# Attention stage of an RWKV and MoE layer: the next chunk's LayerNorm and mix steps are issued one slot earlier on VectorE

**Profile.** How to read it: one execution, slowest core, us unless ns; L and a number is a source line. 1 busy time by engine, 2 the same in 40 slices (tenths; PEclk the granted TensorE clock), 3 DMA queues, 4 the chain that set the end, 5 groups by cost and what they waited for, 6 DMA issues and landing times.

```text
span 2844.2 us, 21499 instructions; the slowest of 8 cores (2827.4 to 2844.2 us)
## 1 busy us (share of the span) xinstructions
PE 1861.1 (65%) x7497; PEld 784.0 (28%) x7648; DVE 1278.9 (45%) x1772; ACT 326.9 (11%) x551; POOL 67.9 (2%) x88
## 2 busy tenths in 40 slices
PE   3415414325122678787887888878878888788787
PEld 1102202102010333333333333333333333333333
DVE  4475474574458541342442443433434424334244
ACT  0310210310310000101001001010010010010100
POOL 0000000000010000000000000000000000000000
PEclk8656757667566789998998989989889889889898
DMA  6502403304017000032131221321321213213202
GB/s 149 89 30 41 77 0 59 59 0 76 13 18 116 17 8 1 0 52 37 15 51 16 38 37 15 52 37 15 52 32 20 38 16 51 37 15 52 30 0 118
DMA packets 69306, 112.77 MB, mean 40 GB/s; under 512 B 2592, under 2 KB 37424, under 8 KB 68160
## 3 DMA queue, kind: packets, MB, share of 16 engines
q0 software_dynamic: 63856, 94.50, 21.5%
q1 hardware_dynamic: 5344, 16.91, 1.7%
HBM read 197.28 MB, written 8.52 MB: 72 GB/s over the span
## 4 chain that ended last, share of the span: by engine, by line
PE 53%; DVE 10%; issue 2%; ACT 1%; DVEq 0%; DMA 0%; ACTq 0%; POOLq 0%
PE pc L702 18%; PE pc L728 16%; PE pc L716 15%; DVE h L771 4%; DVE sg L770 4%; PE pc L667 2%; PE pc L686 1%; ACT sg L800 1%; PE pc L675 1%; DVE h L741 1%; DVE acc L744 1%; DVE acc L779 0%; DVE h L753 0%; DVEq L36 0%; DMA cb<-comb_dram 0%
## 5 line engine op out<-in xcount | busy, mean ns | idle before, releaser
L702 PE MATMUL pc<-ln2x,wsl 128*128 128x512 bf16 x1882 | 515.7, 437 | 194.7 <-ACT sg L800 190.1
L770 DVE TENSOR_TENSOR sg<-sg,pc 128x512 f32<-128x512 f32 x240 | 165.0, 687 | 822.1 <-PE pc L716 803.1
L728 PE MATMUL pc<-h,wsl 128*128 128x512 bf16 x1882 | 458.4, 404 | 103.7 <-DVE h L771 100.3
L716 PE MATMUL pc<-ln2x,wsl 128*128 128x512 bf16 x1881 | 425.1, 379 | 2.2
L779 DVE TENSOR_TENSOR acc<-acc,pc 128x512 f32<-128x512 f32 x480 | 330.2, 688 | 182.8 <-PE pc L728 144.2
L702 PEld LDWEIGHTS pc<-ln2x,wsl 128*128 128x128 bf16 x1920 | 206.4, 110 | 502.9 <-issue 341.5
L800 ACT ACTIVATE sg<-pc 128x512 f32<-128x512 f32 x240 | 143.3, 597 | 1522.2 <-PE pc L702 1016.0
L728 PEld LDWEIGHTS pc<-h,wsl 128*128 128x128 bf16 x1920 | 189.9, 102 | 372.1 <-issue 192.2
L369 PE MATMUL pb<-mx,wsla 128*128 128x512 bf16 x501 | 131.0, 426 | 241.8 <-DVE mx L225 214.4
L716 PEld LDWEIGHTS pc<-ln2x,wsl 128*128 128x128 bf16 x1920 | 187.6, 98 | 230.2
L771 DVE TENSOR_TENSOR h<-sg,cb 128x512 bf16<-128x512 f32 x240 | 166.1, 692 | 25.4 <-DVE sg L770 0.5
(11 more groups left out here) (121 smaller groups left out, 910.1 us busy)
## 6 DMA issues: line engine op xcount, KB each, us to landing
wsl<-gw POOLq DMA_DIRECT2D x15, 1024.0 KB, 9.4
wsl<-uw POOLq DMA_DIRECT2D x15, 1024.0 KB, 11.5
wsl<-dw POOLq DMA_DIRECT2D x15, 1024.0 KB, 10.0
acc<-x SPq DMA_DIRECT2D x4, 2048.0 KB, 23.6
wsla<-wk POOLq DMA_DIRECT2D x4, 2048.0 KB, 16.6
wsla<-wv POOLq DMA_DIRECT2D x4, 2048.0 KB, 18.6
wsla<-wr POOLq DMA_DIRECT2D x4, 2048.0 KB, 27.9
wsla<-wo POOLq DMA_DIRECT2D x4, 2048.0 KB, 16.6
```

Of the source, the lines that this page charges most:

```text
L702: inst = t.matmul(pc4[tc][:], slot_ap(3 * e)[:, kc, ocI * 128:(ocI + 1) * 128], ln2x[:, kc, 2 + tc * 512: 2 + (tc + 1) * 512], start=(kc = ...
L716: inst = t.matmul(pc4[4 + tc][:], slot_ap(3 * e + 1)[:, kc, ocI * 128:(ocI + 1) * 128], ln2x[:, kc, 2 + tc * 512: 2 + (tc + 1) * 512], sta ...
L728: inst = t.matmul(pc4[(oc % 2) * 4 + tc][:], slot_ap(3 * e + 2)[:, kcI, oc * 128:(oc + 1) * 128], h[:, kcI, tc * 512:(tc + 1) * 512], star ...
L770: VS.do(lambda sl=sl, tc=tc: v.tensor_tensor(sl[:], sl[:], pc4[4 + tc][:], OP.mult))
```

**Old kernel.**

| | before |
|---|---|
| time, median of 2 runs | 2848.48 us (2847.14 to 2849.82) |
| the profiled execution, its own time | 2846.01 us |
| span of the slowest core in the profile | 2844.2 us (eight cores 2827.4 to 2844.2) |
| busy: PE, DVE, ACT | 65%, 45%, 11% of the span |
| stretch 137 to 330 us: DVE, PE, ACT busy | 113.72, 74.89, 32.40 of 193 us |
| stretch 1200 to 2844 us: PE, DVE busy | 1345.76, 650.20 of 1644 us |

**Computes.**

```python
x = x + attn(layernorm(x))
x = x + ffn(layernorm(x))        # 15 experts, a shared expert, a router; not touched

def attn(x):
    xx = shift(x)                                   # previous token, 0 for the first
    xk = x * time_mix_k + xx * (1.0 - time_mix_k)   # xv and xr alike
    k, v, r = xk @ W_key.T, xv @ W_value.T, xr @ W_receptance.T
    w = -exp(time_decay)
    wkv = _wkv(w, time_first, k, v)                 # per channel, a recurrence over the tokens
    return (sigmoid(r) * wkv) @ W_output.T
```

**Patch.**

`pre_cast` of the next chunk moves ahead of the loop over the sub-blocks, straight behind the evacuation of the values. Each of the other three moves one slot earlier: `pre_maux` from behind `l` = 1 to behind `l` = 0, `pre_normk` from 2 to 1, `pre_mixv` from 3 to 2. Nothing is added or taken away, and the other engines' programs are the same.

```diff
                     VS.ms[f"v:vevac{s_}"] = VS.v
+                    if s_ + 1 < NSC:
+                        pre_cast(s_ + 1)
                     for l in range(4):
...
                         if s_ + 1 < NSC:
                             if l == 0:
-                                pre_cast(s_ + 1)
+                                pre_maux(s_ + 1)
                             elif l == 1:
-                                pre_maux(s_ + 1)
+                                pre_normk(s_ + 1)
                             elif l == 2:
-                                pre_normk(s_ + 1)
-                            else:
                                 pre_mixv(s_ + 1)
```

**After the run.** Change in run time: -1.2%.

| | before | after |
|---|---|---|
| time, median | 2847.12 us (6 runs) | 2816.82 us (7 runs) |
| ratio after / before, 95% interval | | 0.9881 [0.9851, 0.9911] |
| the profiled execution, its own time | 2846.01 us | 2816.84 us |
| span of the slowest core in the profile | 2844.2 us | 2815.3 us |
| busy: PE, DVE, ACT | 1861.1, 1278.9, 326.9 us | 1861.9, 1278.8, 327.5 us |

The kernel is 30 us faster by the medians (1.1%); the ratio is a little lower, and one of the runs before, of 2871.65 us, stands 22 us above the next. No engine does less work; what went is idle time. In some executions one half of the chip or all of it ran at a lower TensorE clock and took longer; all times and ratios here leave these out.

The account below looks back on a forecast made before the run. VectorE and ScalarE alternating up to the key evacuation were taken to bound the attention stage. A gain of 3 x 9.8 = 29 us, less 1 us for TensorE's clock, gave 2820 us, range 2808 to 2834.

Parts of the forecast that it names:

- the gap for 9.77 us per chunk: VectorE between sub-blocks 1 and 2: mean and variance leave it, 6.67 us of it idle; 29 us over three chunks.
- the cast and squares are free in the wait for the sigmoids: Sub-block 0: VectorE waits 21.59 us for ScalarE's sigmoids, so cast and squares placed there cost nothing.
- their old place, the gap behind it, stays 5.3 us long without them: Between sub-blocks 0 and 1: ScalarE's exponentials end the gap at 142.43 us whatever stands in it.
- the key product ends well before it is needed: TensorE, next chunk's keys: the product is done well before it is needed; no size given.
- what brings the key evacuation forward brings everything behind it forward: Chunk end: the evacuation opens output product, value weights and value product; it starts 9.8 us earlier for three chunks.
- 1 us off for TensorE's clock: Output product on TensorE: it follows a longer pause, for which 1 us in all is set against the gain.
- the strongest way to the other side: Output products at low clock throughout, 27.5 us instead of 16 to 19, some 31 us over three chunks: 2850 us.

**Why the prediction was right.**

The recurrence of a chunk runs on VectorE in four sub-blocks, numbered 0 to 3. A gap is the time on VectorE between the end of one and the start of the next; in it ScalarE makes the exponentials that the next one needs. At the end of the chunk VectorE evacuates the keys of the next chunk from PSUM, and TensorE and the weight transfer go on from there.

The main cause of the 30 us is the gap between sub-blocks 1 and 2. Before, it lasted 9.9 us: 3.2 us of mean and variance, then 6.67 us in which VectorE idled while ScalarE made first the root of the variance and then the exponentials. ScalarE's timeline of chunk 0 before the change:

```profile
164.74 0.58 ACT L311 ACTIVATE pb<-pb 128x512 f32<-128x512 f32 x1 [6.09 <-DVE pb L207]
165.41 0.58 ACT L312 ACTIVATE pb<-pb 128x512 f32<-128x512 f32 x1
166.08 1.06 ACT L319 ACTIVATE e_t<-k_sb 128x1024 f32<-128x1024 bf16 x1
167.23 3.85 ACT L321 ACTIVATE a_t<-k_sb,par_sb 128x128 f32<-128x128 bf16 x8
```

L311 and L312 are the root, which waits for the variance (L207); L319 and L321 are the exponentials. After the change the root is made before sub-block 1 ends, and the exponentials wait for nothing but that end:

```profile
160.00 0.58 ACT L311 ACTIVATE pb<-pb 128x512 f32<-128x512 f32 x1
160.67 0.58 ACT L312 ACTIVATE pb<-pb 128x512 f32<-128x512 f32 x1
162.78 1.06 ACT L319 ACTIVATE e_t<-k_sb 128x1024 f32<-128x1024 bf16 x1 [1.53 <-DVE sry L284]
```

Meanwhile VectorE does the normalization, work that had to be done anyway. The stretch from the end of sub-block 0 to the evacuation of the next keys is 89.49 us instead of 99.26 in the first chunk, 90.17 instead of 99.94 in the second and 89.84 instead of 99.22 in the third: 28.9 us together, of 30.3 measured (2847.12 to 2816.82 us).

- The prediction took the gap for 9.77 us per chunk, counted from the start of the mean, and three times that, 29 us, for the gain. Shown: 9.77, 9.77 and 9.38 us. It splits in two. With the cast, mean and variance alone moved, and the normalization and value mix in their old slots, the kernel took 2831.8 us against 2845.3, 13.5 us less: the gap shrank to the 5.32 us of bare exponentials, 4.6 us per chunk, since the root no longer stood ahead of them. The rest, 5.2 us per chunk, is that each of ScalarE's exponentials has VectorE work over it: with the value mix alone put back one gap of 5.32 us stood bare again, and the kernel took 2832.6 us, 12.7 us less than before instead of 30.
- It said that the cast and squares are free in the wait for the sigmoids in sub-block 0, and that their old place, the gap behind it, stays 5.3 us long without them. Shown: moved alone they brought nothing (ratio 1.0003 [0.9993, 1.0013]); the idle time went from 21.59 to about 16.7 us in one place, and from 0.53 to 5.33 us in the other. The gap behind sub-block 0 then gives room to the mean and variance. That is what the early cast is for: with it put back, the cast, the sums on TensorE and the mean and variance stood in a row for 14.1 us in this gap, and the kernel took 2840.9 and 2842.8 us in its two runs.
- It said that the key product ends well before it is needed. Shown: with normalization and value mix put back the key product started at 205.82 us, with the value mix alone put back at 181.40, and the output product behind it at 237.96 and 237.80.
- It said that what brings the key evacuation forward brings everything behind it forward. Shown: the lead was 8.5 us at the first evacuation of next keys, 18.9 at the second, 28.9 at the third, 29.7 at the second LayerNorm's first sums, and 28.9 at the end. In the profiled execution after the change the first product began 1.05 us later (52.85 us against 51.80), which is missing from each lead.
- It took 1 us off for TensorE's clock after a longer pause, and named as the strongest way to the other side that the output products would run at the low clock throughout, for 2850 us. The term of 1 us was off, and it is small. The output product of chunk 1 followed a pause of 17.18 us before and 35.53 us after, and took 16.12 and 15.84 us; over all four chunks the matmuls of this product were busy 66.3 us before and 65.5 after. The longer pause cost nothing. The waits for the value weights fell a little too, from 57.9 to 56.4 us in all, which may be chance.

The forecast was 2820 us and the time is 2816.82. Of the 3.2 us between them 1.4 are the starting point: the forecast was worked from 2848.48 us, and with more runs the kernel before came to 2847.12. The term for the clock is another 1; the rest is not told apart.

The Trainium skill, "Perfetto Trace Analysis", section "Optimization Strategy", advises to find the gaps on the engine in question, to see which semaphore releases each, and to make what it depends on start sooner. The trace agrees: the idle time of 6.67 us names ScalarE's exponentials as its releaser, and ScalarE's root ahead of them names VectorE's variance, which only VectorE's own order of work made late.

**What to carry to other kernels.**

Where two engines hand work to and fro in a loop, list the gaps of the one with the larger share. A gap costs the larger of the other's latency and the work put into it, as long as the other engine doesn't wait for that work; where it does, as for the variance here, the two add up (9.9 us instead of 5.3). Independent work belongs one piece to a gap, so that no gap is bare and none holds a chain that crosses to another engine; moving the head of the chain into a long wait earns nothing alone, yet it is what frees the slots behind it. A sum over the gaps on both sides of the change gave this result to a few microseconds.

**What the runs showed of the hardware.**

TensorE's loss after a pause did not grow with the pause. These are the weight loads (PEld, one for each matmul) that begin chunk 0's output product, before the change, after 14.46 us without a load:

```profile
242.74 0.14 PEld L369 LDWEIGHTS pb<-sry,wsla 128*128 128x128 bf16 x2 [14.46 <-issue]
243.15 0.15 PEld L369 LDWEIGHTS pb<-sry,wsla 128*128 128x128 bf16 x1 [0.28 <-issue]
243.58 0.15 PEld L369 LDWEIGHTS pb<-sry,wsla 128*128 128x128 bf16 x1 [0.28 <-issue]
```

and after the change, following 33.03 us:

```profile
234.21 0.14 PEld L369 LDWEIGHTS pb<-sry,wsla 128*128 128x128 bf16 x2 [33.03 <-issue]
234.63 0.15 PEld L369 LDWEIGHTS pb<-sry,wsla 128*128 128x128 bf16 x1 [0.28 <-issue]
235.05 0.15 PEld L369 LDWEIGHTS pb<-sry,wsla 128*128 128x128 bf16 x1 [0.28 <-issue]
```

Both start at one matmul in 0.43 us, the lower of TensorE's two levels, 1.2 GHz. The Trainium skill, "TensorE: Matmul & The Clock Gate", section "Wait — 56ns, not 53.3ns?", gives 426.7 ns from start to start at 512 columns and 1.2 GHz; the trace agrees. The granted clock over the whole output product was 0.72 of full speed before (242 to 262 us) and 0.73 after (234 to 253 us). In chunk 1 the output product took 16.60 us after a pause of 16.66 us (normalization and value mix put back) and 16.62 us after one of 40.76 us (value mix alone put back). In these two the loads stand 0.43 us apart until 441.96 us (from 436.86) and until 441.68 (from 436.57). So in this kernel the longer pause of each pair, 33 us against 14 and 41 against 17, cost the output product no more than the shorter one.
